# New static orders, bias columns, the gate bias on GpSimd and block-contiguous loads in a graph block on eight cores

### Which function is being tuned?

```python
def gnn(h, adj, Wg0, bg0, Wg1, bg1, Wih, Whh, bih, bhh):    # biases zero-mean random, adj 256 x 256
    h = relu(einsum('ts,bsh->bth', adj, h @ Wg0 + bg0))
    h = relu(einsum('ts,bsh->bth', adj, h @ Wg1 + bg1))
    for p in range(1, 5):                                    # windows of p rows
        nw = T // p
        wins = h[:, :nw * p, :].reshape(B * nw, p, 128)
        last = lstm_last(Wih[p-1], Whh[p-1], bih[p-1], bhh[p-1], wins)   # gates i, f, g, o; zero start
        h = h.at[:, arange(nw) * p + p - 1, :].set(last.reshape(B, nw, 128))
    return h

h = maximum(layernorm(x), 0.0)              # x: 32 x 256 x 128, float32
x = x + gnn(h, adj, ...)
h = maximum(layernorm(x), 0.0)
q, k, v = heads(h @ W)                      # 4 heads of 32
attn = softmax(q @ k.T / sqrt(32) + where(adj == 0, -inf, 0))
out = x + attn @ v
```

### What does the change do?

It replaces the four engine orders by new ones and does four things beside that. The load of x is laid out in DRAM so that each of its four transfers is one contiguous block, and the first two LSTM input weights become two loads of one block each. The two convolution biases become columns that ride behind the adjacency load; bg1 is made a diagonal matrix on GpSimd and is added by C1 with two more products on TensorE, where C1c on VectorE had added it from replicated rows. B0c and C1c move to ScalarE. The LSTM gate bias rides behind the convolution weights and is computed by two operations on GpSimd, where four on VectorE had done it. The three zero matmuls ("zr") move from the start of the TensorE order to the attention part, and the layer norm's second power (PW1 of item 1) now stands behind the two new stages on GpSimd.

In the tail of the orders stages change places and, some, engines. Of those the old and the new lists name: ScalarE takes over HN 0,0, KC 1,1 and VC 0,1 from VectorE and gives QC 1,0, KC 1,0, HN 1,0, HN 1,1, VC 1,1 and RD 0,1 to it; of the 16 PC copies it has 9 where it had 8.

```diff
 ORDER = {
     "tensor": [
-        ("B0", 0), ("zr", 0, 3), ("G1", 0, 0), ("G2", 0, 0), ("G1", 0, 1), ("C1", 0), ("G3", 0, 0), ("G2", 0, 1), ("G1", 1, 0),
-        ("G3", 0, 1), ("G4", 0), ("G2", 1, 0), ("G1", 1, 1), ("x", 0, 0, 0), ("xl", 0, 0, 0), ("G3", 1, 0),
...
+        ("B0", 0), ("G1", 0, 0), ("C1", 0), ("G2", 0, 0), ("G1", 0, 1), ("G3", 0, 0), ("G2", 0, 1), ("G1", 1, 0),
+        ("G3", 0, 1), ("G4", 0), ("G1", 1, 1), ("G2", 1, 0), ("x", 0, 0, 0), ("xl", 0, 0, 0), ("G2", 1, 1),
...
+        ("T2", 1, 0), ("h", 1, 10, 1), ("V", 1, 0), ("zr", 0, 3), ("V", 0, 1), ("T1", 1, 1), ("S", 0, 0), ("K", 1, 0),
...
     "scalar": [
-        ("LC", 0, 0), ("LC", 0, 1), ("Z", 0, 0), ("LC", 1, 1), ("LC", 1, 0), ("H2", 0, 1), ("H2", 0, 0),
-        ("Z", 1, 1), ("ga", 0, 0, 0), ("ga", 0, 0, 1), ("th", 0, 0), ("ga", 0, 1, 0), ("ga", 0, 1, 1), ("th", 0, 1),
...
+        ("LC", 0, 0), ("B0c", 0), ("LC", 0, 1), ("C1c", 0), ("LC", 1, 0), ("Z", 0, 1), ("LC", 1, 1), ("Z", 1, 0),
+        ("H2", 0, 0), ("H2", 0, 1), ("ga", 0, 0, 0), ("ga", 0, 0, 1), ("th", 0, 0), ("ga", 0, 1, 0), ("ga", 0, 1, 1),
...
     "vector": [
-        ("LA", 0, 0), ("LB", 0, 0), ("LA", 0, 1), ("LB", 0, 1), ("LA", 1, 1), ("B0c", 0), ("LA", 1, 0), ("LB", 1, 1),
-        ("LB", 1, 0), ("H1", 0, 0), ("Z", 0, 1), ("bias", 0), ("C1c", 0), ("H1", 0, 1), ("Y1", 0, 0), ("Z", 1, 0),
-        ("Y1", 0, 1), ("H1", 1, 0), ("H2L", 0, 0), ("H2L", 0, 1), ("Y1", 1, 0), ("H1", 1, 1), ("c", 0, 0),
...
+        ("LA", 0, 0), ("LB", 0, 0), ("LA", 0, 1), ("LB", 0, 1), ("LA", 1, 0), ("Z", 0, 0), ("LB", 1, 0), ("H1", 0, 0),
+        ("LA", 1, 1), ("H1", 0, 1), ("Y1", 0, 0), ("LB", 1, 1), ("Y1", 0, 1), ("H2L", 0, 0), ("Z", 1, 1), ("H1", 1, 0),
+        ("H1", 1, 1), ("H2L", 0, 1), ("c", 0, 0), ("Y1", 1, 0), ("hh", 0, 0), ("Y1", 1, 1), ("hl", 0, 0), ("c", 0, 1),
...
     "gpsimd": [
-        ("PW1", 0, 0), ("PW1", 0, 1), ("PW1", 1, 1), ("PW1", 1, 0), ("W", 1), ("W", 0), ("W", 2), ("PW2", 0, 0),
-        ("PW2", 0, 1), ("PW2", 1, 0), ("PW2", 1, 1),
+        ("PW1", 0, 0), ("diag", 0), ("bias", 0), ("PW1", 0, 1), ("PW1", 1, 0), ("PW1", 1, 1), ("W", 0), ("W", 1),
+        ("W", 2), ("PW2", 0, 0), ("PW2", 0, 1), ("PW2", 1, 0), ("PW2", 1, 1),
...
         warm, table_warm = sb("warm", [P, BANK], BF16), sb("table_warm", [P, 1])
-        minus_half, ones = sb("minus_half", [P, TILES]), sb("ones", [P, P])
+        minus_half, minus_ones = sb("minus_half", [P, TILES]), sb("minus_ones", [P, P])
+        bias_scale, bg1_diag = sb("bias_scale", [P, MAX_SKIP, 4]), sb("bg1_diag", [P, P])
...
-        adjt = sb("adjt", [P, HALF_T, T])
-        gcn = sb("gcn", [P, 3 * D + 1])
-        wg0, wg1, bg1_rep, bg0_col = gcn[:, 0:D], gcn[:, D:2 * D], gcn[:, 2 * D:3 * D], gcn[:, 3 * D:3 * D + 1]
+        adj_in = sb("adj_in", [P, HALF_T * T + 2])
+        adjt = adj_in[:, 0:HALF_T * T].rearrange("p (t q) -> p t q", t=HALF_T)
+        bg0_col, bg1_col = adj_in[:, HALF_T * T:HALF_T * T + 1], adj_in[:, HALF_T * T + 1:HALF_T * T + 2]
+        gcn = sb("gcn", [P, 2 * D + 8 * MAX_SKIP])
+        wg0, wg1 = gcn[:, 0:D], gcn[:, D:2 * D]
+        lstm_bias = gcn[:, 2 * D:].rearrange("p (a k g) -> p a k g", a=2, k=MAX_SKIP)
         wih, whh = sb("wih", [P, MAX_SKIP, 4, P]), sb("whh", [P, MAX_SKIP - 1, 4, P])
-        lstm_bias = sb("lstm_bias", [P, 2, MAX_SKIP, 4])
...
-                sp.dma_start(xn[:, 0, batch_tiles(b)], x_nat[:, 0, batch_tiles(b)]).then_inc(x_nat_in[0][b], 16)
+                sp.dma_start(xn[:, 0, batch_tiles(b)], x_nat[0, b]).then_inc(x_nat_in[0][b], 16)
             sp.dma_start(gcn[:], gcn_w).then_inc(gcn_w_in, 16)
-            sp.dma_start(lstm_bias[:], lstm_b).then_inc(lstm_b_in, 16)
-            sp.dma_start(wih[:, 0:SPLIT_P], wih_t[:, 0:SPLIT_P]).then_inc(wih_in, 16)
-            sp.dma_start(whh[:, 0:1], whh_t[:, 0:1]).then_inc(whh_in, 16)
-            sp.dma_start(wih[:, SPLIT_P:], wih_t[:, SPLIT_P:]).then_inc(wih_rest_in, 16)
-            sp.dma_start(whh[:, 1:], whh_t[:, 1:]).then_inc(whh_rest_in, 16)
+            for p in range(SPLIT_P):
+                sp.dma_start(wih[:, p], wih_t[p]).then_inc(wih_in[p], 16)
+            sp.dma_start(whh[:, 0:1], whh_t).then_inc(whh_in, 16)
+            sp.dma_start(wih[:, SPLIT_P:], wih_rest).then_inc(wih_rest_in, 16)
+            sp.dma_start(whh[:, 1:], whh_rest).then_inc(whh_rest_in, 16)
             sp.dma_start(xt[:], x_t).then_inc(x_t_in, 16)
             sp.dma_start(wqkv[:], qkv_w).then_inc(qkv_w_in, 16)
             sp.dma_start(mask[:], adj_q).then_inc(adj_q_in, 16)
...
+            nc.gpsimd.memset(bias_scale[:], 0.5).then_inc(zeroed, 1)
+            pool.wait_ge(zeroed, 3)
+            nc.gpsimd.memset(bias_scale[:, :, GATE_G:GATE_G + 1], 1.0).then_inc(zeroed, 1)
             for stage in ORDER["gpsimd"]:
                 name = stage[0]
-                if name == "W":
+                if name == "diag":
+
+                    pool.wait_ge(adj_t_in, 16)
+                    pool.wait_ge(ident_ready, 1)
+                    nc.gpsimd.tensor_tensor(bg1_diag[:], ident[:], bg1_col.to_broadcast([P, P]), ALU.mult).then_inc(diag_ready, 1)
+                elif name == "bias":
+
+                    pool.wait_ge(gcn_w_in, 16)
+                    nc.gpsimd.tensor_tensor(bias_sum[:], lstm_bias[:, 0], lstm_bias[:, 1], ALU.add).then_inc(bias_step, 1)
+                    pool.wait_ge(zeroed, 4)
+                    pool.wait_ge(bias_step, 1)
+                    nc.gpsimd.tensor_tensor(gate_bias[:], bias_sum[:], bias_scale[:], ALU.mult).then_inc(gate_bias_ready, 1)
+                elif name == "W":
 
                     n = stage[1]
-                    src, loaded = ((wih[:, 0], wih_in), (wih[:, 1], wih_in), (whh[:, 0], whh_in))[n]
+                    src, loaded = ((wih[:, 0], wih_in[0]), (wih[:, 1], wih_in[1]), (whh[:, 0], whh_in))[n]
                     pool.wait_ge(loaded, 16)
                     nc.gpsimd.tensor_copy(w_hi[:, n], src).then_inc(w_step, 1)
...
-                        last = mm(dst, ones[:], adjt[:, st, :], start=st == 0, stop=st == HALF_T - 1)
+                        last = mm(dst, minus_ones[:], adjt[:, st, :], start=st == 0, stop=st == HALF_T - 1)
                     last.then_inc(*fill(stage))
                 elif name == "C1":
 
                     pe.wait_ge(*was_read(("B0", 0)))
                     dst = claim(stage)
+                    pe.wait_ge(gcn_w_in, 16)
+                    pe.wait_ge(diag_ready, 1)
                     for t in range(HALF_T):
-                        last = mm(dst[:, t * D:(t + 1) * D], minus_bias0[:, t * P:(t + 1) * P], wg1, start=True, stop=True)
+                        mm(dst[:, t * D:(t + 1) * D], minus_ones[:], bg1_diag[:], start=True, stop=False)
+                        last = mm(dst[:, t * D:(t + 1) * D], minus_bias0[:, t * P:(t + 1) * P], wg1, start=False, stop=True)
                     last.then_inc(*fill(stage))
                 elif name == "G1":
...
-            act.dma_start(adjt[:], adj_t).then_inc(adj_t_in, 16)
+            act.dma_start(adj_in[:], adj_t).then_inc(adj_t_in, 16)
             for b in range(SB):
-                act.dma_start(xn[:, 1, batch_tiles(b)], x_nat[:, 1, batch_tiles(b)]).then_inc(x_nat_in[1][b], 16)
+                act.dma_start(xn[:, 1, batch_tiles(b)], x_nat[1, b]).then_inc(x_nat_in[1][b], 16)
...
+                elif name == "B0c":
+                    use = ("B0", 0)
+                    act.wait_ge(*was_filled(use))
+                    act.wait_ge(adj_t_in, 16)
+                    nc.scalar.activation(minus_bias0[:], bank_of(use)[:, 0:T], ACT.Copy, scale=bg0_col).then_inc(*release(use))
+                elif name == "C1c":
+                    use = ("C1", 0)
+                    act.wait_ge(*was_filled(use))
+                    nc.scalar.activation(bias1[:].rearrange("p t d -> p (t d)"), bank_of(use)[:, 0:HALF_T * D], ACT.Copy,
+                                         scale=-1.0).then_inc(*release(use))
...
-                if name == "bias":
-
-                    dve.wait_ge(lstm_b_in, 16)
-                    tt(bias_sum[:], lstm_bias[:, 0], lstm_bias[:, 1], ALU.add).then_inc(bias_step, 1)
-                    dve.wait_ge(bias_step, 1)
-                    ts(gate_bias[:, :, GATE_F:GATE_O + 1], bias_sum[:, :, GATE_F:GATE_O + 1], 0.5, None, ALU.mult)
-                    ts(gate_bias[:, :, GATE_I:GATE_I + 1], bias_sum[:, :, GATE_I:GATE_I + 1], 0.5, None, ALU.mult).then_inc(gate_bias_ready, 1)
-                    nc.vector.tensor_copy(gate_bias[:, :, GATE_G:GATE_G + 1], bias_sum[:, :, GATE_G:GATE_G + 1]).then_inc(gate_bias_ready, 1)
-                elif name == "mask":
+                if name == "mask":
...
-                    dve.wait_ge(gcn_w_in, 16)
-                    ts(minus_bias0[:], bank_of(use)[:, 0:T], bg0_col, -1.0, ALU.mult, ALU.mult).then_inc(*release(use))
+                    dve.wait_ge(adj_t_in, 16)
+                    ts(minus_bias0[:], bank_of(use)[:, 0:T], bg0_col, None, ALU.mult).then_inc(*release(use))
...
```

(63 more changed lines are left out.)

### What does the profiler show before the change?

One profiled execution on the slowest core, in us unless ns is written; L12 is line 12 of the kernel. 1 busy time (PEld: TensorE's weight loads), 2 busy tenths in 40 slices (PEclk: granted clock), 3 DMA queues, 4 the chain that ended last, 5 costly groups with the idle time before them and its releaser, 6 DMA issues.

```text
span 93.2 us, 1882 instructions; the slowest of 8 cores (90.0 to 93.2 us)
## 1 busy us (share of the span) xinstructions
PE 81.9 (88%) x611; PEld 67.3 (72%) x611; DVE 70.7 (76%) x260; ACT 63.1 (68%) x203; POOL 11.7 (13%) x21
## 2 busy tenths in 40 slices
PE   4958796979999999999999999999588995999950
PEld 1314594869999899999999999777256874766620
DVE  1029999229699994856989797784999999999980
ACT  0502450248698959977867788372999999999910
POOL 3005499500000000000020000220002000000000
PEclk9999999999999999999999999999999999999999
DMA  1998998000000000000000000000000000001031
GB/s 19 224 201 159 276 418 330 11 0 0 11 0 4 0 0 0 0 7 0 0 0 0 0 0 7 0 0 4 0 0 0 7 4 0 0 0 56 7 106 62
DMA packets 2601, 4.46 MB, mean 48 GB/s; under 512 B 416, under 2 KB 1696, under 8 KB 2592
## 3 DMA queue, kind: packets, MB, share of 16 engines
q1 hardware_dynamic: 2160, 3.82, 14.5%
q10 hardware_dynamic: 432, 0.52, 1.7%
HBM read 3.82 MB, written 0.52 MB: 47 GB/s over the span
## 4 chain that ended last, share of the span: by engine, by line
PE 50%; ACT 23%; DVE 16%; DMA 6%; issue 2%; POOL 1%
ACT probs L695 14%; PE gate_ps L508 11%; PE gate_ps L549 10%; PE gate_ps L505 8%; DMA xn<-x_nat 6%; ACT gate L666 4%; PE work_ps L471 4%; DVE stats L715 2%; PE work_ps L625 2%; PE gate_ps L605 2%; PE gate_ps L523 2%; DVE h_nat L748 2%; PE work_ps L605 2%; ACT probs_t L706 2%; DVE mv L719 1%
## 5 line engine op out<-in xcount | busy, mean ns | idle before, releaser
L666 ACT ACTIVATE gate<-gate_ps,gate_bias 128x128 f32<-128x128 f32 (+2 forms) x78 | 26.4, 412 | 7.4 <-PE gate_ps L549 4.6
L508 PE MATMUL gate_ps<-h_t,wih 128*128 128x128 f32 (+1 forms) x104 | 16.8, 295 | 0.0
L695 ACT ACTIVATE probs<-probs,neg_max 128x256 f32<-128x256 f32 x32 | 15.9, 512 | 0.0
L508 PEld LDWEIGHTS gate_ps<-h_t,wih 128*128 128x128 f32 x104 | 14.7, 189 | 0.4 <-issue 0.2
L549 PE MATMUL gate_ps<-h_step,whh 128*128 128x128 f32 (+1 forms) x80 | 12.7, 294 | 0.0
L549 PEld LDWEIGHTS gate_ps<-h_step,whh 128*128 128x128 f32 x80 | 10.8, 190 | 0.7 <-issue 0.3
L673 ACT ACTIVATE tanh_c<-cell 128x256 f32<-128x256 f32 (+2 forms) x22 | 7.8, 360 | 2.7 <-DVE cell L807 2.0
L408 POOL TENSOR_TENSOR rstd<-veps,minus_half 128x2 f32<-128x2 f32 x4 | 2.8, 690 | 50.1 <-DVE veps L722 50.1
L874 DVE CUSTOM_DVE_ANT_0 probs<-work_ps,mask 128x256 f32<-128x256 f32 x16 | 6.0, 420 | 1.3 <-PE work_ps L593 1.2
L645 ACT ACTIVATE h_nat<-h_nat,rstd 128x128 f32<-128x128 f32 x8 | 2.7, 392 | 6.3 <-POOL rstd L402 5.1
L695 ACT ACTIVATION_READ_ACCUMULATOR probs<-probs,neg_max 128x1 f32 x32 | 6.6, 205 | 0.0
(11 more groups left out here) (143 smaller groups left out, 187.5 us busy)
## 6 DMA issues: line engine op xcount, KB each, us to landing
wih<-wih_t SPq DMA_DIRECT2D x2, 512.0 KB, 9.5
whh<-whh_t SPq DMA_DIRECT2D x1, 512.0 KB, 10.4
xt<-x_t SPq DMA_DIRECT2D x1, 512.0 KB, 10.0
out<-y_t SPq DMA_DIRECT2D x4, 128.0 KB, 1.8
adjt<-adj_t ACTq DMA_DIRECT2D x1, 256.0 KB, 6.0
xn<-x_nat SPq DMA_DIRECT2D x2, 128.0 KB, 5.8
xn<-x_nat ACTq DMA_DIRECT2D x2, 128.0 KB, 6.5
whh<-whh_t SPq DMA_DIRECT2D x1, 256.0 KB, 9.2
```

What stands on the lines that cost most here:

```text
L508: last = mm(gate_ps[s][:, part, at:at + n], wih[:, p - 1, g, :], window(s, i), start=first, stop=FIRST[i], skip_group_check=True)
L666: nc.scalar.activation(gate[:, s, i % 2, g, 0:n], gate_ps[s][:, part, at:at + n], ACT.Tanh, bias=gate_bias[:, p - 1, g:g + 1], scale=(1.0 ...
L695: last = nc.scalar.activation(probs[:, s, stage[2], qt, :], probs[:, s, stage[2], qt, :], ACT.Exp, scale=-1.0, bias=neg_max[:, s, b, qt, h ...
```

### How long did it take before?

| what | value |
|---|---|
| time, median of 3 runs | 94.95 us (94.83 to 95.41) |
| the profiled execution | 95.0 us, span 93.2 us on its slowest core |
| spans of the 8 cores | 90.0 to 93.2 us, granted TensorE clock 0.994 to 1.0 |
| busy, share of the span | TensorE 88%, VectorE 76%, ScalarE 68%, GpSimd 13% |
| chain that ended last | TensorE 50%, ScalarE 23%, VectorE 16%, DMA 6%, waiting for nothing shown 2%, GpSimd 1% |

### What did the forecast say?

VectorE was taken to limit the start and TensorE the stretch behind it, bounding the gain at 2.5 us. 2.1 us off the chain less 0.4 us back gave about 1.6 us: 93.4 us, 8 times in 10 between 92.2 and 94.9.

### Faster or slower?

Run time went down by 0.87%.

| kernel | time, median | ratio to the kernel before (95% interval) |
|---|---|---|
| before, 17 runs beside the changed one | 95.79 us (94.83 to 97.48) | |
| changed, 17 runs | 94.78 us (94.28 at the lowest) | 0.9913 [0.9885, 0.9941] |

The change makes the kernel 0.9% faster by this ratio, some 0.8 us; 93.4 us had been predicted, and a result within 1% of the kernel before had been given a chance of 0.24. The other 14 took 94.28 to 94.89 us, 94.63 us in the median.

The account below looks back on a forecast made before the run.

Parts of the forecast that it names:

- the last one of the sum: From the start to the kernel's end: the gain of about 1.6 us should reach the end, with 0 to 0.5 us of loss.
- the lead won at the start: Ahead of the LSTM: about 1.6 us gained by taking work off VectorE.
- VectorE as the limit at the start: From 6 to 15 us: VectorE sets the pace, busy 3.39 of 4 us and then 4.90 of 5 us.
- TensorE's idle time as the bound: From 6 to 19 us: a gain can only be TensorE's idle time, at most 2.5 us.
- The 2.1 us taken off the chain: Start, on VectorE: gate bias, 1.15 + 0.49 us, and the read of B0, 0.48 us, leave the chain.
- 0.4 us put back: Start, on TensorE: cost of C1's two more products and of work that TensorE needs anyway.
- The gate bias as 1.15 + 0.49 us of work: Start, on VectorE's chain: the LSTM gate bias counted at 1.15 + 0.49 us, which the change takes off VectorE.
- The loads as contiguous blocks at 0 to 0.3 us: Start: contiguous loads gain 0 to 0.3 us, as the first one ends ahead of VectorE's first work.
- The feared way to the other side: Late convolution weights on GpSimd or a worse-fitting tail lose the lead and 1 us more: 96.0 us; slower by over 1%: 0.10.
- The other half of that warning: Tail: its new order fits worse on the chip, so the lead is lost and 1 us more, 96.0 us.
- The lead carried through the LSTM: LSTM: its products stay the same in number, so the gain of about 1.6 us is kept through it.
- The tail at no gain and little loss: Tail, ScalarE the limit with back-to-back exponentials: no gain from the new orders, 0 to 0.5 us of loss.

### Why was the prediction wrong?

The step that failed is the last one of the sum: that the lead won at the start would reach the end, with 0 to 0.5 us of loss. On the slowest core of each profile the first LSTM product came 2.4 us earlier (17.04 against 19.42 us; 1.6 us was predicted), and the last attention product only 0.37 us earlier: 2.0 us were lost. A second step was never taken: the zero matmuls that the change moves into the tail had no part in the sum, and the 0.9% that was measured goes with them. Without them the changed kernel took 95.28 us, ratio 1.0012 [0.9972, 1.0052], the time of the kernel before.

1. **VectorE as the limit at the start, TensorE's idle time as the bound: right.** A bound of 2.5 us was read from the idle time between 6 and 19 us, which fell from 2.5 to 1.1 us. Up to its first LSTM product TensorE was idle 4.5 us before and 2.3 us after, and the lead was 2.4 us. (The 2.1 us taken off the chain less 0.4 us put back are 1.7 us; about 1.6 us was taken.)

2. **The gate bias as 1.15 + 0.49 us of work: wrong in kind.** Its operations are 0.17 us each. They had been held by GpSimd's subtraction and cast of the LSTM weights, which the trace shows ending at the same moments. The difference matters, because a wait doesn't go away with the work. In the changed kernel it fell on another stage: the centering of the last item of x took up to 1.90 us, where 0.47 us is its length. With that stage moved two places forward, ahead of GpSimd's subtraction, the kernel took 93.85 us (94.63 us with it in its place), ratio 0.9874 [0.9808, 0.9940], and the first LSTM product came 1.0 us earlier in the median of the cores. The old kernel with only its gate bias moved out of GpSimd's way shows the 0.17 us too, but no gain in its time, 0.9989 [0.9938, 1.0041]. In each of the seven runs compared, TensorE's clock had fallen on at least one core (mean 0.982 or less), and in five the slowest core was one of these.

3. **The loads as contiguous blocks at 0 to 0.3 us: too small.** With the old layouts put back into the changed kernel the ratio was 1.0009 [0.9958, 1.0060] in place of 0.9913, and the median 95.12 in place of 94.63 us: 0.5 to 0.9 us, with the two first weight loads joined again in the same edit. The kernel's time is that of the latest of 8 cores, and the layout acts on when that one's rows land; a page of one core doesn't show this. A look at all cores would have: before the change seven cores started the LSTM at 18.7 to 19.4 us, and core 7, whose rows were early, at 16.2 us (1.1 us of that because its gate bias did not wait).

4. **The feared way to the other side, late convolution weights on GpSimd: not taken.** GpSimd waited 0.21 us for them, the second power came at 7.86 us (8.72 us before), and the split of the LSTM weights began at 11.98 us (11.90 us before). The other half of that warning, that the tail order fits worse, is what happened, and it cost 0.9 us.

5. **The lead carried through the LSTM: nearly.** 0.6 us went there. TensorE is idle 0.8 us in place of 0.2 us from 24 to 40 us, as it waits 0.81 us in one place for ScalarE's gates.

6. **The tail at no gain and little loss: wrong, and the largest single loss.** From the first to the last exponential it is 20.80 us, 19.86 us before. Before, ScalarE was busy all 19.86 us; after, 19.95 of 20.80 us. It waits in four places, 0.26 us for a transpose and three times for maxima of VectorE:

```profile
69.73 0.60 ACT L749 ACTIVATE probs_t<-gate_ps 128x512 f32<-128x512 f32 x1 [0.26 <-PE gate_ps L638]
71.48 0.51 ACT L738 ACTIVATE probs<-probs,neg_max 128x256 f32<-128x256 f32 x1 [0.17 <-DVE neg_max L908]
75.88 0.51 ACT L738 ACTIVATE probs<-probs,neg_max 128x256 f32<-128x256 f32 x1 [0.19 <-DVE neg_max L908]
78.64 0.51 ACT L738 ACTIVATE probs<-probs,neg_max 128x256 f32<-128x256 f32 x1 [0.20 <-DVE neg_max L908]
```

   (ScalarE's timeline of the changed kernel; in brackets the idle time before and what ended it.) The prediction had counted ScalarE's other work between its exponentials and found it unchanged, and that holds. It had not asked when the maxima would be ready. VectorE's own work there is hardly more, 19.73 us, 19.34 us before, so it is its place that counts. The maxima behind the last two waits start at 75.07 us, after VectorE was idle 0.41 us for scores of TensorE (VectorE's timeline):

```profile
75.07 0.42 DVE L908 CUSTOM_DVE_ANT_0 probs<-gate_ps,mask 128x256 f32<-128x256 f32 x1 [0.41 <-PE gate_ps L625]
```

   Which of the moved stages makes them late (four copies, HN 1,0, HN 1,1, QC 1,0 and KC 1,0, went to VectorE, other work left it, and TensorE's list changed too) was not tested. What the whole tail costs was: with the new start, the old tail orders and five zero matmuls in TensorE's idle places, the kernel took 93.43 us, ratio 0.9837 [0.9794, 0.9880]. The changed kernel without zero matmuls, in the four runs in which the clock held on every core, took 94.47 us beside it, 1.0 us more. That 93.43 us is also the number predicted for the change is in part luck, as the prediction had no term for the clock.

7. **What the prediction left out: the zero matmuls.** They move from the start of TensorE's list to the attention part, and the sum gave them no term. In the old tail behind the new start, without them, the granted clock of TensorE fell to 0.50 for some 3 us on 4 of 8 cores, and each took 1.1 us longer; with zero matmuls there it fell on none, and the median time was 93.43 in place of 94.03 us. The changed kernel without its three zero matmuls was 0.9 us slower by the ratios, 1.0012 [0.9972, 1.0052] in place of 0.9913. In 8 of its 12 runs two or three cores have a mean clock of 0.982, and these runs took 95.34 us in the median, the other four 94.47 us. The Trainium skill, page "TensorE: Matmul & The Clock Gate", section "What's actually happening", says that a gate grants 1.2 GHz by default and the full 2.4 GHz only while the engine is busy enough; the falls to 0.50 agree.

So the main cause: nearly all of the 2.4 us that the start gained is lost on the way, 0.6 us in the first LSTM steps, 0.3 us up to the exponentials and 0.9 us in a tail in which ScalarE now waits for maxima. In runs in which the clock held on every core the old and the changed kernel take the same time, 94.58 and 94.63 us. The measured 0.9% comes from the three zero matmuls in the tail, with which TensorE's clock held on every core; without them the kernel has the old time. What stays open is how the 2.4 us divide between the layouts and the moved work, as neither alone gives its share: by their ratios the changed kernel without the layouts has no gain, nor has the old kernel with only the gate bias moved.

### What carries over to other kernels?

Before taking an operation's length as its work, look for the same operation at another place or on another core: 128 x 8 elements that take 1.15 us here and 0.17 us there are a wait, and the row of GpSimd beside it says for what. Where a new order moves work between two engines, ask when each input of the limiting engine will be ready: the sum of the work on the engine that feeds it hardly changed here (19.34 and 19.73 us), and the limiting engine waited all the same. And a kernel on 8 cores ends with the latest: read every core in every run, both for landing times and for the granted clock, before a profile of one execution stands for the kernel. See what keeps TensorE busy in its thin stretches before leaving it out.

### What was not expected of the hardware?

- Three kinds of VectorE operation from SBUF to SBUF (tensor-scalar, copy, and the addition of two SBUF tiles) were held to the end of GpSimd's instruction, even on 128 x 4 elements: 0.17 us became 1.15 us, 0.47 us for two became 1.90 us, and the addition, 0.16 us long, took 0.46 us on core 2 of the kernel before. Operations that read PSUM kept their 0.41 us. GpSimd's power on 128 x 2 elements, 0.69 us long, held up nothing: two centerings beside it took their 0.47 us.
- TensorE's granted clock fell to 0.50 though the engine had never been idle for over 0.8 us at a time; it had been busy 1.28 and 1.33 us in the two stretches of 2 us before. It did so on 4 of 8 cores running the same program, and a core that had been busy 1.23 and 1.33 us kept its clock.
- Five matmuls on zeros, put into TensorE's idle time, took the median of the kernel with the old tail from 94.03 to 93.43 us; their intervals overlap, but without them three of four runs had cores with a mean clock of 0.981 or 0.982, and with them none of six. Leaving three such matmuls out of the changed kernel took it from 0.9913 to 1.0012, with intervals that lie apart.
